# Identity weight halves issued one stage of shift rows sooner, its bound moved forward, two engines reordered

## What was changed

Both halves of the identity weight wait for a landing one stage earlier, and the gate weight gets a wait of its own for `nm_in[2]`. The identity's sums, bound, spread and unit move ahead on ScalarE, VectorE and TensorE, and the gate's bound ahead of `messages(2)`. Behind that, the relus, high parts, low parts, and some norms are put in another order; the low parts of the down weight each move one place back, and `weight_parts(UP_OF, 3)` goes between `norm_shift(0, A_OF)` and `copy_x(1)`.

```diff
 # TensorE order
-    order += [(("layer1_message", 0, 0), None), (("layer1_message", 0, 1), None), (("sum", 2), 5), (("layer1", 0, 2), 6), (("w_sums", IDENTITY_OF), 0), (("message", 2), 4)]
+    order += [(("w_sums", IDENTITY_OF), 0), (("layer1_message", 0, 0), None), (("layer1_message", 0, 1), None), (("sum", 2), 5), (("layer1", 0, 2), 6), (("message", 2), 4)]
 # ScalarE
             weight_rows(IDENTITY_OF, 0)
+            weight_rows(IDENTITY_OF, 1)
             exps(1, 0)
-            weight_rows(IDENTITY_OF, 1)
+            weight_rows(IDENTITY_OF, 2)
+            weight_rows(IDENTITY_OF, 3)
             exps(1, 1)
             exps(1, 2)
             shift(3)
-            weight_rows(IDENTITY_OF, 2)
+            weight_rows(GATE_OF, 0)
             exps(1, 3)
+            weight_rows(GATE_OF, 1)
             relu(0, 0)
-            weight_rows(IDENTITY_OF, 3)
-            weight_rows(GATE_OF, 0)
-            weight_rows(GATE_OF, 1)
+            relu(0, 1)
             exps(1, 4)
-            relu(0, 1)
             relu(0, 2)
...
 # VectorE
             messages(0)
-            mlp_constants()
             messages(1)
             weight_bound(IDENTITY_OF)
-            messages(2)
             weight_unit(IDENTITY_OF)
             weight_bound(GATE_OF)
+            mlp_constants()
+            messages(2)
             weight_parts(IDENTITY_OF, 0, 2)
             weight_parts(IDENTITY_OF, 2, 4)
             weight_unit(GATE_OF)
             messages(3)
             weight_parts(IDENTITY_OF, 4, 6)
+            residual(0, 0)
             weight_bound(UP_OF)
-            residual(0, 0)
+            weight_parts(IDENTITY_OF, 6)
+            weight_unit(UP_OF)
+            weight_parts(UP_OF, 0, 1)
+            weight_bound(DOWN_OF)
             weight_parts(GATE_OF, 0, 1)
-            weight_unit(UP_OF)
-            weight_parts(IDENTITY_OF, 6)
-            weight_parts(UP_OF, 0, 1)
-            weight_parts(GATE_OF, 1, 2)
+            residual(1, 0)
             weight_parts(UP_OF, 1, 2)
-            residual(1, 0)
-            weight_parts(UP_OF, 2, 3)
             residual(0, 1)
             norm_stats(0, XN_OF)
             norm_shift(0, XN_OF)
             normed(0)
-            weight_bound(DOWN_OF)
             residual(1, 1)
+            copy_x(0)
+            weight_parts(GATE_OF, 1, 2)
             norm_stats(1, XN_OF)
-            weight_parts(UP_OF, 3)
-            copy_x(0)
+            weight_parts(UP_OF, 2, 3)
             norm_shift(1, XN_OF)
-            normed(1)
             weight_parts(GATE_OF, 2)
             weight_unit(DOWN_OF)
-            weight_parts(DOWN_OF, 0, 1)
+            normed(1)
             add_identity(0, 0)
             add_identity(0, 1)
             norm_stats(0, A_OF)
             norm_shift(0, A_OF)
+            weight_parts(UP_OF, 3)
             copy_x(1)
             attended_rows(0, 0)
...
             scale_rows(1, GATE_OF)
-            weight_parts(DOWN_OF, 2, 3)
+            weight_parts(DOWN_OF, 1, 2)
...
             gate(1)
+            weight_parts(DOWN_OF, 2, 3)
             scale_gate(1)
+            up(1)
             weight_parts(DOWN_OF, 3)
-            up(1)
             inner_rows(1)
 # GpSimd
             for k in range(2):
-                pool.wait_ge(nm_in[1 + k], 64)
+                pool.wait_ge(nm_in[k], 64)
...
+            pool.wait_ge(nm_in[2], 64)
             load_weight(GATE_OF, wg_t)
```

More of the change, by code:

```diff
@@ L102, in pe_order @@
         order += scores(0, p)
-    order += weigh(0) + turn(3) + scores(1, 0) + weigh(1)
-    order += scores(1, 1) + [(("layer1", 0, 0), 6)] + scores(1, 2) + [(("layer1", 0, 1), 7)] + scores(1, 3)
-    order += [(("layer1_message", 0, 0), None), (("layer1_message", 0, 1), None), (("sum", 2), 5), (("layer1", 0, 2), 6), (("w_sums", IDENTITY_OF), 0), (("message", 2), 4)]
+    order += weigh(0) + turn(3) + scores(1, 0) + weigh(1) + scores(1, 1) + [(("layer1", 0, 0), 6)] + scores(1, 2) + [(("layer1", 0, 1), 7)] + scores(1, 3)
+    order += [(("w_sums", IDENTITY_OF), 0), (("layer1_message", 0, 0), None), (("layer1_message", 0, 1), None), (("sum", 2), 5), (("layer1", 0, 2), 6), (("message", 2), 4)]
     order += scores(1, 4) + [(("layer1_message", 0, 2), None)] + scores(1, 5) + [(("layer1", 0, 3), 7)] + scores(1, 6) + [(("layer1_message", 0, 3), None)] + scores(1, 7)
@@ L776, in _ @@
             exps(1, 6)
+            relu(0, 3)
             exps(1, 7)
-            relu(0, 3)
             weight_rows(UP_OF, 0)
             weight_rows(UP_OF, 1)
+            high_part(GATE_OF, 0)
             relu(1, 0)
-            high_part(GATE_OF, 0)
+            weight_rows(DOWN_OF, 0)
+            relu(1, 1)
             high_part(GATE_OF, 1)
             high_part(GATE_OF, 2)
-            relu(1, 1)
-            weight_rows(DOWN_OF, 0)
+            relu(1, 2)
+            high_part(GATE_OF, 3)
             high_part(UP_OF, 0)
-            relu(1, 2)
+            weight_rows(DOWN_OF, 1)
             relu(1, 3)
             high_part(UP_OF, 1)
-            high_part(UP_OF, 2)
-            weight_rows(DOWN_OF, 1)
-            high_part(UP_OF, 3)
             normed(0)
             copy_x(0)
-            high_part(GATE_OF, 3)
+            high_part(UP_OF, 2)
             normed(1)
-            high_part(DOWN_OF, 0)
+            high_part(UP_OF, 3)
             copy_x(1)
@@ L801, in _ @@
             exp_q(0)
-            high_part(DOWN_OF, 1)
-            high_part(DOWN_OF, 2)
+            high_part(DOWN_OF, 0)
             normed_bf16(0)
@@ L807, in _ @@
             copy_q(0, GATE_OF)
+            high_part(DOWN_OF, 1)
             quantized_up(0)
@@ L813, in _ @@
             copy_q(1, GATE_OF)
+            high_part(DOWN_OF, 2)
             quantized_up(1)
-            high_part(DOWN_OF, 3)
             copy_q(1, UP_OF)
@@ L818, in _ @@
             copy_inner(0)
+            high_part(DOWN_OF, 3)
             copy_inner(1)
@@ L1232, in _ @@
             attended_rows(0, 2)
-            weight_parts(DOWN_OF, 1, 2)
+            weight_parts(DOWN_OF, 0, 1)
             add_attention(0, 0)
```

## What the kernel has to compute

```python
x = x + tanh(g_xattn[0]) * attention_and_mlp(layernorm(x), ctx)   # 16 heads, 128 landmarks, conv MLP with relu
x = x + tanh(g_ffn[0])   * (layernorm(x) @ identity.T)            # 1024 x 1024 weight, float32
x = x + tanh(g_xattn[1]) * linear_attention(layernorm(x), ctx, ctx)
x = x + tanh(g_ffn[1])   * quantized_swiglu(layernorm(x))         # gate, up, down
```

## Baseline

| | before |
|---|---|
| median of 3 runs | 199.29 us (199.11 to 199.71) |
| the profiled execution's own time | 199.85 us |
| its span, slowest core | 197.8 us (cores 194.2 to 197.8) |
| PE busy | 179.3 us (91%) |
| DVE busy | 148.7 us (75%) |
| ACT busy | 101.7 us (51%) |
| PE busy in 90 to 100, 100 to 110, 110 to 120 us | 10.00, 10.00, 10.00 us |
| DVE busy in the same three stretches | 9.54, 9.58, 9.65 us |
| DMA from GpSimd's queue (q0) | 11.53 MB |

### Profiler output for the unedited kernel

The page is one execution under the profiler, slowest core; times in us unless marked ns, Lnnn a source line. Parts: engine busy times, 40 slices in busy tenths (PEclk is TensorE's granted clock), DMA queues, the critical chain, the costliest instruction groups (busy, mean ns, idle before and its releaser), DMA issues.

```text
span 197.8 us, 2579 instructions; the slowest of 8 cores (194.2 to 197.8 us)
## 1 busy us (share of the span) xinstructions
PE 179.3 (91%) x918; PEld 97.7 (49%) x918; DVE 148.7 (75%) x274; ACT 101.7 (51%) x141; POOL 29.5 (15%) x34
## 2 busy tenths in 40 slices
PE   7978889999989979999999999999999879699971
PEld 7767345377644324334324444354565676345430
DVE  0026689957689776079989999898879869999684
ACT  2002464564599595998860985752252155585010
POOL 4001000029310030003002000130001340650000
PEclk9999999999999999999999999999999969999999
DMA  4899982000434759903904800000000000000022
GB/s 120 178 378 329 307 229 84 2 3 3 81 136 135 296 160 298 377 20 45 371 8 109 316 2 0 2 0 0 0 3 0 0 0 3 0 0 0 2 106 106
DMA packets 6701, 20.81 MB, mean 105 GB/s; under 512 B 737, under 2 KB 1058, under 8 KB 6690
## 3 DMA queue, kind: packets, MB, share of 16 engines
q0 software_dynamic: 2976, 11.53, 17.5%
q1 hardware_dynamic: 3282, 8.06, 13.1%
q10 hardware_dynamic: 432, 1.07, 1.8%
HBM read 19.55 MB, written 1.05 MB: 104 GB/s over the span
## 4 chain that ended last, share of the span: by engine, by line
PE 39%; DVE 23%; issue 5%; ACT 3%; POOL 1%; DVEq 0%; POOLq 0%
PE bank L313 39%; DVE BIG L1106 4%; DVE SUMS L977 3%; DVE NMAX L957 3%; DVE TST L992 2%; DVE EARLY L1104 1%; DVE EARLY L1106 1%; POOL TRSTD L1273 1%; DVE XA L987 1%; ACT QT_RAW L683 1%; DVE XA L1048 1%; DVE BIG L962 1%; DVE EXPS_MORE L1042 1%; ACT EXPS_MORE L669 0%; ACT MSG L658 0%
## 5 line engine op out<-in xcount | busy, mean ns | idle before, releaser
L957 DVE TENSOR_REDUCE NMAX<-bank 128x4 f32<-128x512 f32 x32 | 20.4, 684 | 5.4 <-PE bank L313 5.3
L647 ACT ACTIVATE BIG<-bank,SCALE 128x512 f32<-128x512 f32 x32 | 20.1, 680 | 5.3 <-PE bank L313 5.2
L313 PE MATMUL bank<-EARLY,XN 128*128 128x512 f16 x96 | 21.5, 379 | 0.1
L313 PE MATMUL bank<-BIG 128*128 128x256 f16 (+1 forms) x96 | 19.2, 310 | 2.0 <-DVE KV L929 0.6
L313 PE MATMUL bank<-BIG,QT_RAW 128*128 128x512 f16 x64 | 14.5, 379 | 2.1 <-ACT QT_RAW L683 2.1
L313 PEld LDWEIGHTS bank<-BIG 128*128 128x128 f16 x96 | 8.3, 97 | 14.8 <-issue 4.4
L977 DVE RECIPROCAL SUMS<-bank 128x512 f32<-128x512 f32 x4 | 13.4, 3354 | 2.6 <-PE bank L313 2.6
L313 PE MATMUL bank<-XN,W1A 128*128 128x512 f32 x32 | 15.2, 596 | 0.0
L313 PE MATMUL bank<-MSG,W1M 128*128 128x512 f32 x32 | 14.7, 592 | 0.0
L313 PEld LDWEIGHTS bank<-EARLY,XN 128*128 128x128 f16 x96 | 9.3, 98 | 10.5 <-issue 0.3
L313 PE MATMUL bank<-H,W2T 128*128 128x512 f32 x32 | 14.2, 595 | 0.0
(11 more groups left out here) (191 smaller groups left out, 328.2 us busy)
## 6 DMA issues: line engine op xcount, KB each, us to landing
EARLY<-in_ident_t POOLq DMA_DIRECT2D x2, 2048.0 KB, 10.4
BIG<-in_wu_t POOLq DMA_DIRECT2D x2, 1024.0 KB, 8.6
BIG<-in_wd_t POOLq DMA_DIRECT2D x2, 1024.0 KB, 8.3
XA<-in_x ACTq DMA_DIRECT2D x2, 512.0 KB, 12.4
EARLY<-in_ctx_t SPq DMA_DIRECT2D x2, 512.0 KB, 12.1
EARLY<-in_ctx_in SPq DMA_DIRECT2D x1, 1024.0 KB, 15.9
QT_RAW<-in_wg_t POOLq DMA_DIRECT2D x1, 1024.0 KB, 13.0
EXPS_MORE<-in_wg_t POOLq DMA_DIRECT2D x1, 1024.0 KB, 14.9
```

The costliest lines, as they stand in the source:

```text
L313: return nc.tensor.matmul(dst, l, r, start=first, stop=last, **kw)
L647: nc.scalar.activation(PT[:, z % 2, p % GP, e, :], src[:], ACT.Exp, scale=SCALE[:]).then_inc(done, 1)
L957: nc.vector.tensor_reduce(NMAX[:, t:t + 2, 2 * p:2 * p + 2], src[:].rearrange("p (t e k) -> p t e k", t=2, k=LAND), AX_X, ALU.max, negate= ...
```

## Forecast, written ahead of the run

The prediction took TensorE, not VectorE, to bound the kernel where the change acts. Its terms, -0.44 + 0.5 + 0.25 = +0.3 us, about no change, gave 199.6 us, range 198.3 to 200.9.

## Measured

The kernel now needs 2.3% more time.

The changed kernel took a median of 203.76 us (203.61 to 205.17) beside 199.50 us (199.11 to 199.85) for the kernel before: a ratio of 1.0227, with a 95% interval of 1.0196 to 1.0258. It is slower by about 4.3 us, outside the forecast range.

The account below looks back on a forecast made before the run.

Parts of the forecast that it names:

- What bounds the kernel: Where the change acts: TensorE, busy for all of 90 to 120 us, sets when layers end; relieving VectorE brings little.
- The gain of 0.44 us at the third sums: TensorE's idle time at 83.50, waiting for ScalarE's exponentials, was expected to go with both identity halves in sooner: -0.44 us.
- Shift rows delayed by the load, counted as 0.5 us: Identity load beside stage 1's shift rows: 3.19 us slower would hold the scores 1.05 us; half taken, +0.5 us.
- A low part ahead of the attended rows, counted as 0.25 us: On VectorE, a 1.27 us low part where 0.79 us was idle: 0.48 us more, of which +0.25 us counted.
- The case for slower, 200.8 us: Whole 1.05 us lost at the scores, 0.48 us at the attended rows, 0.44 us wait staying; chance of slower 0.38.

## Looking back

### Why the prediction was wrong

The main cause of the loss is that stage 1's four shift rows land late when the first identity half is issued ahead of them. In the profile TensorE then waits 0.7 to 4.1 us at the scores, depending on the core, and the slowest core sets the time. Moving that one issue alone, in the kernel before, took 202.61 us (ratio 1.016); leaving out three quarters of that load in the changed kernel took 199.62 us (1.0027), about the time before.

- **What bounds the kernel.** The prediction held that TensorE, not VectorE, sets the end. That fits: on the slowest core all matmuls compared behind the fourth sums (the matmuls with ones that add up the exponentials, one group for each stage) moved by 5.56 to 5.58 us, though VectorE's list was rearranged.
- **The gain of 0.44 us at the third sums, from both halves coming sooner.** Right for the core it was read from: there TensorE no longer waits, and 0.47 us were won between the first and the fourth sums. But in the profile before only two of eight cores had that wait (0.44 us on core 1, 0.5 on core 3). Core 6, whose span was the same 197.8 us, had none, and its way from the first to the fourth sums took 31.79 us before and 31.82 after. So the slowest of eight cores had little to gain.
- **Shift rows delayed by the load, counted as 0.5 us.** This is the step that failed. The prediction named the right wait, but it took the delay that stage 2's rows show in the kernel before (3.19 us), found 1.05 us of it at the scores, and then halved that because the load overlaps only part of the stage. On the slowest core the rows landed at 64.8 us instead of 58.57: a delay of over 6 us, 4.05 us of it in TensorE's wait. The halving had no row behind it. (The 3.19 us was itself read a little short, as it sets GpSimd's issue against a landing; from the copy's end to GpSimd's issue both times, 4.26 and 7.73 us, it is 3.47.) The overlap was whole: the half is issued at 50.98 us behind 1 MB of smoothing factors, and the DMA engines are 92 to 104% busy from 54 to 63 us, while all four rows are sent. None of their packets moved before 62 us, so the price was the time until the loads queued ahead were nearly through, and not a fixed delay. The kernel before let its rows land in an empty stretch (57 to 60 us, DMA share 0.01). With the smoothing factors loaded behind the gate weight the same early half was through before 60 us, and the time was 199.64 us.
- **The clock, not in the sum.** On the slowest core the granted clock was 0.55 and 0.50 from 63 to 69 us, that is 1.2 GHz for about that stretch instead of 2.4 GHz, after TensorE had stood still for 4.05 us. A pair of matmuls went from 0.59 to 1.06 us, and the way from the scores to the first sums from 5.05 to 6.85 us: 1.80 us more. The Trainium skill, "TensorE: Matmul & The Clock Gate", Part 1, says that the array is throttled by default and that activity releases the clock. The trace agrees on this core, with 0.50 to 0.55 behind the wait and 1.00 again from 72 us; on core 5 the clock stayed at 1.00 behind a wait of 3.27 us.
- **Slowest of eight, not in the sum.** The prediction reckoned with one core's rows. The waits spread from 0.7 to 4.1 us, and the slowest core, another one in each of the four executions, gives the time. The two longest waits, 4.0 and 3.3 us, fell on the two cores whose DMA engines moved only 131 and 173 GB/s in 54 to 57 us, where the other six moved 268 to 361; what slowed them is open. The price of a transfer that varies between cores is its worst case, not its middle.
- **A low part ahead of the attended rows, counted as 0.25 us.** What may show of it is small and not at the end. On the slowest core GpSimd's step in the norm behind the first tile's attention starts 5.79 us later than before (158.40 beside 152.61), 0.2 us more than the rest. Its step in the second tile's norm, for which the next attention matmuls wait, starts 5.57 us later (162.42 beside 156.85), and those matmuls 5.58.
- **The case for slower, 200.8 us.** It named the right wait, but capped it at 1.05 us by the delay of another stage.

What the reordering is worth by itself stays open. With three quarters of the early load left out, and with the smoothing factors loaded later, the changed order took 199.62 and 199.64 us, about the time before. The 0.47 us won inside one core's trace doesn't show in the median, and in the profile before six of eight cores had no such wait to lose. With the waits of both identity halves put back and the new order kept it took 208.23 us, since ScalarE's list then waits for data that comes late, ahead of exponentials that TensorE needs.

### What to carry to other kernels

Before a bulk load is moved earlier, list the small transfers that will be in flight beside it and who waits for them; a few kilobytes that gate the matmuls are worth more than megabytes with slack. Price such a meeting by the time at which all that is queued ahead will have moved, on the worst core, and not by a delay seen at another stage. Count on how many cores a wait that is to be removed stands at all. A long wait of TensorE costs more than its length when the clock falls behind it: here 4.05 us of waiting was followed by 1.80 us more.

### What the runs showed of the hardware

- Single-row sends behind bulk loads land about when the load ends: in the changed kernel the last of them landed 7.04 us after its issue, at 64.80 us, with the DMA engines still 71% busy in 63 to 66 us. They did not start before: in 54 to 62 us the engines of core 1 moved 388 packets of GpSimd's queue and none of theirs. The Trainium skill, "DMA: Bandwidth & Descriptors", section "Queues, rings and completion order", says that each DMA engine takes turns between the queues that have work, a packet at a time. By that alone a few kilobytes should slip in early; the trace does not show such turns in those 8 us, and no run here shows what held the rows back.
- Busy DMA engines need not move much, and cores differ in it under the same loads. With two loads of smoothing factors (one row spread over 128 partitions) ahead of the identity half, core 1 showed 104% busy at 131 GB/s and core 5 109% at 173 in 54 to 57 us, while the other six showed 92 to 104% at 268 to 361. In the run with the smoothing factors loaded later, core 1 showed 100% at 393 GB/s in that stretch. Why two cores were so slow is not shown.
- The clock did not follow the length of the wait alone. Core 2 waited 2.33 us for the rows and showed 0.53 from 63 to 66 us; core 5 waited 3.27 us and stayed at 1.00 from 54 to 75 us. Where cores fall is not explained by these runs.
